# Replanned step orders on four engines in a two-layer gated block (autocorrelation, product-key experts, rope attention, mixture of experts)

**Profiler page.** How to read it: one execution, slowest core, us unless ns; L and a number is a source line. 1 busy time by engine, 2 the same in 40 slices (tenths; PEclk the granted TensorE clock), 3 DMA queues, 4 the chain that set the end, 5 groups by cost and what they waited for, 6 DMA issues and landing times.

```text
span 409.1 us, 8601 instructions
## 1 busy us (share of the span) xinstructions
PE 370.1 (90%) x3104; PEld 299.5 (73%) x3104; DVE 300.3 (73%) x1223; ACT 203.8 (50%) x409; POOL 106.3 (26%) x243
## 2 busy tenths in 40 slices
PE   8989989898778777778999997989999999999996
PEld 6978765578756554556877986878778877788996
DVE  5899789899878999669998658999316762253554
ACT  2553456630031025339477543846873699735521
POOL 5810203032360005322512537341142400020000
PEclk9998999975598888999899999999999999999999
DMA  7970000000022000000000000000000000000000
GB/s 236 358 293 0 2 2 3 0 2 2 1 76 105 2 2 2 1 2 0 2 2 2 2 0 2 2 14 2 2 0 2 2 15 1 2 2 6 8 0 15
DMA packets 6009, 11.96 MB, mean 29 GB/s; under 512 B 1870, under 2 KB 4430, under 8 KB 5455
## 3 DMA queue, kind: packets, MB, share of 16 engines
q1 hardware_dynamic: 5966, 11.41, 7.8%
HBM read 10.89 MB, written 0.52 MB: 28 GB/s over the span
## 4 chain that ended last, share of the span: by engine, by line
PE 63%; DVE 26%; ACT 5%; issue 4%; POOL 2%; DVEq 0%; ACTq 0%; POOLq 0%
PE ps L1266 60%; DVE Xb L1108 5%; DVE mx L1172 4%; DVE tix L1002 2%; DVE Y L1098 1%; ACT probs L724 1%; PE ps L1548 1%; PE ps L1607 1%; DVE pk L1029 1%; POOL Sb L491 1%; DVE top L995 1%; DVE HDb L1123 1%; DVE HDb L1131 1%; DVE Gb L952 1%; ACT L625 1%
## 5 line engine op out<-in xcount | busy, mean ns | idle before, releaser
L1266 PE MATMUL ps<-dnb,Sb 128*128 128x128 f32 x448 | 56.0, 277 | 3.0 <-DVE xnb L1230 1.5
L1266 PEld LDWEIGHTS ps<-dnb,Sb 128*128 128x128 f32 x448 | 53.4, 192 | 7.0 <-issue 3.3
L1266 PEld LDWEIGHTS ps<-Y,Xb 128*128 128x128 f16 x640 | 44.2, 166 | 13.1 <-issue 6.4
L1266 PE MATMUL ps<-Y,Xb 128*128 128x32 f16 (+1 forms) x640 | 47.0, 239 | 5.7 <-DVE Sb L1128 2.5
L625 ACT ACT_TABLE_LOAD x37 | 47.5, 1283 | 0.7
L529 ACT ACTIVATE Sb<-ps 128x256 f32<-128x256 f32 (+2 forms) x54 | 26.5, 493 | 39.1 <-PE ps L1266 21.8
L767 ACT ACTIVATE Sb<-ps 128x256 f32<-128x256 f32 x84 | 31.2, 381 | 28.8 <-PE ps L1266 28.7
L1266 PE MATMUL ps<-ctxTb,sb_guT 128*128 128x256 f32 x168 | 43.2, 393 | 0.6 <-ACT ctxTb L529 0.6
L1266 PE MATMUL ps<-Xb,sb_guT 128*128 128x256 f32 x168 | 40.9, 384 | 0.0
L1108 DVE TENSOR_TENSOR Xb<-elT,grid 128x2048 f16<-128x2048 f16 x32 | 39.7, 1262 | 0.9 <-PE ps L1266 0.7
L1172 DVE TENSOR_REDUCE mx<-ps 128x8 f32<-128x2048 f32 x16 | 36.6, 2289 | 4.0 <-PE ps L1266 3.9
(11 more groups left out here) (291 smaller groups left out, 665.9 us busy)
## 6 DMA issues: line engine op xcount, KB each, us to landing
sb_guT<-in_guT SPq DMA_DIRECT2D x1, 2688.0 KB
dnb<-in_dn SPq DMA_DIRECT2D x1, 1792.0 KB
simb<-in_w_q SPq DMA_DIRECT2D x1, 1024.0 KB, 5.6
simb<-in_w_qT SPq DMA_DIRECT2D x1, 1024.0 KB, 7.3
Gb<-in_dft SPq DMA_DIRECT2D x2, 256.0 KB, 3.2
Gb<-in_ctx SPq DMA_DIRECT2D x1, 512.0 KB, 3.7
sb_x<-in_x SPq DMA_DIRECT2D x1, 512.0 KB, 5.4
sb_downT<-in_downT SPq DMA_DIRECT2D x1, 512.0 KB, 8.6
```

Source lines behind the costliest of these rows:

```text
L1266: return pe.matmul(o, l, r, start=start, stop=stop)
```

**Old kernel.**

| | us |
|---|---|
| median of 3 runs | 413.35 |
| lowest, highest | 411.04, 415.65 |
| the profiled execution, its time | 410.87 |
| its span | 409.1 |
| TensorE matmuls busy | 370.1 |
| VectorE busy | 300.3 |
| ACT busy | 203.8 |
| GpSimd busy | 106.3 |

**Reference program.**

```python
x = x + tanh(g_xattn[0]) * L0_xattn(layernorm(x), ctx, ctx)   # autocorrelation, top 5 delays per head
x = x + tanh(g_ffn[0])   * L0_ffn(layernorm(x))               # product keys, below
x = x + tanh(g_xattn[1]) * L1_xattn(layernorm(x), ctx)        # rope, 16 heads of 8, softmax attention over 256 keys
x = x + tanh(g_ffn[1])   * L1_ffn(layernorm(x))               # below

# L0_ffn, per token and head (8 heads, 2 x 32 keys, 1024 experts)
sx, ix = top_k(sim[0], 8); sy, iy = top_k(sim[1], 8)
scores, pk = top_k(all 64 sums sx + sy, 8); indices = (ix * 32 + iy)[pk]
h = softmax(scores) * gelu(x @ down_embed[indices].T)
out = sum over heads and picks of h * up_embed[indices]

# L1_ffn (8 experts, inner size 336)
probs = softmax(x @ router_w.T); k = argmax(clip(actor(x))) + 1
scores = probs where their rank < k, else 0
out = sum over e of scores[e] * ((silu(x @ gate_w[e].T) * (x @ up_w[e].T)) @ down_w[e].T)
```

**Patch.** The four lists of ORDER from the first lookup to the last store are written anew. No step is added or left out, and no function is touched; where ACT's list changes between functions at other places, the helper's table loads move with it. Cut from the diff, with the parts that lie at the start of the lists:

```diff
     "pe": """
-pick0.0 block0.11 pick0.1 onehots0.0 block0.12 like0.4 like0.5 block0.13 block0.14 block0.15 token0.0 token0.1 token0.2 token0.3 token0.4 token0.5 token0.6 token0.7 mix0.0 pick1.0 pick1.1 onehots1.0 like0.6 like0.7
-turn_20.0 query0.0 warm0.3 turn_q0.0 token1.0 by_query0.0 warm0.4 token1.1 token1.2 by_query0.1 token1.3
-by_query0.2 warm0.5 token1.4 by_query0.3 token1.5 warm0.6 neg_max0.0 token1.6 score0.0 score0.1 token1.7 value0.0
-score0.2 value0.1 mix1.0 score0.3 value0.2 value0.3 out_turn0.0 warm0.7 turn_21.0 attend0.0 query1.0 project0.0
-pick2.0 pick2.1 onehots2.0 warm0.8 turn_q1.0 by_query1.0 turn_30.0 gate0.0 gate0.1 route10.0 by_query1.1 gate0.2 token2.0 route20.0
-by_query1.2 token2.1 gate0.3 gate0.4 gate0.5 by_query1.3 gate0.6 token2.2 down0.0 gate0.7 neg_max1.0 token2.3 gate0.8
...
+like0.4 block0.11 pick0.0 pick0.1 onehots0.0 block0.12 block0.13 like0.5 block0.14 like0.6 token0.0 token0.1 block0.15
+token0.2 token0.3 token0.4 token0.5 token0.6 token0.7 mix0.0 pick1.0 pick1.1 onehots1.0 like0.7 turn_20.0 query0.0
+warm0.3 warm0.4 turn_q0.0 token1.0 by_query0.0 warm0.5 warm0.6 by_query0.1 token1.1 by_query0.2 token1.2 by_query0.3
+warm0.7 token1.3 warm0.8 neg_max0.0 token1.4 score0.0 token1.5 score0.1 value0.0 token1.6 score0.2 token1.7 value0.1
+score0.3 mix1.0 value0.2 value0.3 out_turn0.0 turn_21.0 attend0.0 query1.0 project0.0 turn_q1.0 pick2.0 by_query1.0
+pick2.1 onehots2.0 turn_30.0 by_query1.1 route10.0 gate0.0 gate0.1 route20.0 gate0.2 gate0.3 gate0.4 by_query1.2
+gate0.5 down0.0 by_query1.3 gate0.6 gate0.7 token2.0 neg_max1.0 gate0.8 score1.0 token2.1 gate0.9 score1.1 value1.0
...
     "act": """
-soft0.0 soft0.1 block0.9 block0.10 block0.11 onehots0.0 block0.12 like0.4 like0.5 block0.13 block0.14 block0.15
-soft1.0 soft1.1 onehots1.0 like0.6 like0.7 norms1_b0.0 turn_20.0 turn_q0.0 half1.0 half1.1 soft2.0 half1.2 half1.3 half1.4
...
+soft0.0 soft0.1 block0.9 block0.10 onehots0.0 block0.11 like0.4 block0.12 like0.5 soft1.0 block0.13 block0.14
+block0.15 soft1.1 like0.6 onehots1.0 norms1_b0.0 like0.7 turn_20.0 turn_q0.0 half1.0 half1.1 half1.2 half1.3
...
     "dve": """
-weight0.0 weight0.1 best1.0 groups0.0 place0.0 place0.1 where1.0 weigh0.0 place0.2 place0.3 weigh0.1 best1.1
-place0.4 weigh0.2 weigh0.3 place0.5 where1.1 weigh0.4 place0.6 weigh0.5 place0.7 pair1.0 pair1.1 weigh0.6 weigh0.7
-weight1.0 weight1.1 best2.0 norms10.0 where2.0 groups1.0 rope0.0 place1.0 pair2.0 weigh1.0 place1.1 place1.2 max0.0
-weigh1.1 place1.3 place1.4 weigh1.2 max0.1 weigh1.3 best2.1 max0.2 place1.5 weigh1.4 max0.3 weigh1.5 neg_max0.0
-place1.6 where2.1 weigh1.6 place1.7 weight2.0 weigh1.7 pair2.1 best3.0 weight2.1 norms11.0 best3.1 pair3.0 attend0.0
-where3.0 rope1.0 norms30.0 groups2.0 max1.0 place2.0 place2.1 max1.1 route20.0 weigh2.0 max1.2 place2.2 place2.3
-weigh2.1 max1.3 weigh2.2 neg_max1.0 rank0.0 gather0.0 place2.4 place2.5 gather0.1 weigh2.3 where3.1 weigh2.4 place2.6
...
+weight0.0 weight0.1 best1.0 groups0.0 place0.0 place0.1 pair1.0 place0.2 weigh0.0 place0.3 weigh0.1 where1.0 weigh0.2
+place0.4 place0.5 weigh0.3 best1.1 place0.6 weigh0.4 place0.7 weigh0.5 where1.1 weigh0.6 weigh0.7 pair1.1 weight1.0
+weight1.1 norms10.0 best2.0 where2.0 groups1.0 rope0.0 place1.0 place1.1 place1.2 max0.0 weigh1.0 max0.1 weigh1.1
+max0.2 weigh1.2 place1.3 max0.3 neg_max0.0 place1.4 weigh1.3 place1.5 weigh1.4 pair2.0 place1.6 weigh1.5 place1.7
+weigh1.6 best2.1 weigh1.7 where2.1 pair2.1 norms11.0 weight2.0 attend0.0 best3.0 rope1.0 norms30.0 weight2.1 max1.0
+groups2.0 max1.1 route20.0 place2.0 max1.2 place2.1 max1.3 neg_max1.0 place2.2 weigh2.0 rank0.0 gather0.0 weigh2.1
+place2.3 pair3.0 weigh2.2 gather0.1 place2.4 weigh2.3 place2.5 gather0.2 best3.1 place2.6 weigh2.4 pair3.1 weigh2.5
...
     "pool": """
-look_a0.1 cands1.0 look_a1.0 cands1.1 gap1.0 gap1.1 look_a1.1 norms10.0 cands2.0 look_a2.0 gap2.0 look_a2.1
-cands2.1 gap2.1 cands3.0 norms11.0 addb0.0 cands3.1 norms30.0 times0.0 times0.1 addb1.0 times0.2 times0.3
...
+look_a0.1 cands1.0 cands1.1 look_a1.0 gap1.0 look_a1.1 gap1.1 norms10.0 cands2.0 gap2.0 look_a2.0 cands2.1 addb0.0
+look_a2.1 gap2.1 norms11.0 norms30.0 times0.0 times0.1 times0.2 cands3.0 times0.3 times0.4 times0.5 times0.6 times0.7
...
```

More of the change, by code:

```diff
@@ L66 @@
-pick2.0 pick2.1 onehots2.0 warm0.8 turn_q1.0 by_query1.0 turn_30.0 gate0.0 gate0.1 route10.0 by_query1.1 gate0.2 token2.0 route20.0
-by_query1.2 token2.1 gate0.3 gate0.4 gate0.5 by_query1.3 gate0.6 token2.2 down0.0 gate0.7 neg_max1.0 token2.3 gate0.8
-score1.0 down0.1 score1.1 value1.0 token2.4 score1.2 value1.1 token2.5 score1.3 value1.2 token2.6 down0.2 gate0.9
-value1.3 gate0.10 gate0.11 token2.7 down0.3 gate0.12 out_turn1.0 gate0.13 gate0.14 attend1.0 mix2.0 down0.4 gate0.15
-project1.0 pick3.0 pick3.1 onehots3.0 gate0.16 gate0.17 down0.5 turn_22.0 gate0.18 query2.0 gate0.19 gate0.20 turn_q2.0 down0.6
@@ L71 @@
[L71 to L80, removed]
@@ L81 @@
-gate3.13 down3.2 down3.3 gate3.14 gate3.15 down3.4 gate3.16 gate3.17 gate3.18 gate3.19 down3.5 gate3.20 down3.6
+like0.4 block0.11 pick0.0 pick0.1 onehots0.0 block0.12 block0.13 like0.5 block0.14 like0.6 token0.0 token0.1 block0.15
+token0.2 token0.3 token0.4 token0.5 token0.6 token0.7 mix0.0 pick1.0 pick1.1 onehots1.0 like0.7 turn_20.0 query0.0
+warm0.3 warm0.4 turn_q0.0 token1.0 by_query0.0 warm0.5 warm0.6 by_query0.1 token1.1 by_query0.2 token1.2 by_query0.3
+warm0.7 token1.3 warm0.8 neg_max0.0 token1.4 score0.0 token1.5 score0.1 value0.0 token1.6 score0.2 token1.7 value0.1
@@ new lines @@
+score0.3 mix1.0 value0.2 value0.3 out_turn0.0 turn_21.0 attend0.0 query1.0 project0.0 turn_q1.0 pick2.0 by_query1.0
+pick2.1 onehots2.0 turn_30.0 by_query1.1 route10.0 gate0.0 gate0.1 route20.0 gate0.2 gate0.3 gate0.4 by_query1.2
+gate0.5 down0.0 by_query1.3 gate0.6 gate0.7 token2.0 neg_max1.0 gate0.8 score1.0 token2.1 gate0.9 score1.1 value1.0
+token2.2 down0.1 token2.3 down0.2 gate0.10 token2.4 score1.2 value1.1 gate0.11 gate0.12 token2.5 score1.3 value1.2
+token2.6 down0.3 token2.7 value1.3 gate0.13 gate0.14 out_turn1.0 gate0.15 down0.4 mix2.0 attend1.0 gate0.16 gate0.17
@@ new lines @@
+project1.0 pick3.0 pick3.1 onehots3.0 down0.5 gate0.18 gate0.19 turn_31.0 turn_22.0 gate0.20 route11.0 query2.0
+gate1.0 down0.6 turn_q2.0 route21.0 gate1.1 by_query2.0 token3.0 down0.7 by_query2.1 gate1.2 gate1.3 token3.1
+by_query2.2 token3.2 gate1.4 gate1.5 by_query2.3 down1.0 token3.3 gate1.6 neg_max2.0 gate1.7 gate1.8 score2.0 gate1.9
+down1.1 token3.4 down1.2 score2.1 token3.5 value2.0 token3.6 value2.1 gate1.10 token3.7 gate1.11 score2.2 mix3.0
+score2.3 gate1.12 value2.2 gate1.13 down1.3 gate1.14 turn_23.0 value2.3 query3.0 down1.4 turn_q3.0 gate1.15
@@ new lines @@
+out_turn2.0 by_query3.0 gate1.16 attend2.0 gate1.17 project2.0 by_query3.1 gate1.18 gate1.19 down1.5 by_query3.2
+turn_32.0 gate1.20 down1.6 gate2.0 by_query3.3 route12.0 gate2.1 route22.0 gate2.2 neg_max3.0 down1.7 score3.0 gate2.3
+down2.0 gate2.4 score3.1 value3.0 gate2.5 gate2.6 down2.1 gate2.7 gate2.8 value3.1 score3.2 down2.2 gate2.9 gate2.10
+value3.2 score3.3 gate2.11 down2.3 value3.3 gate2.12 out_turn3.0 gate2.13 gate2.14 attend3.0 gate2.15 project3.0
+gate2.16 down2.4 gate2.17 down2.5 gate2.18 turn_33.0 gate2.19 down2.6 gate2.20 route13.0 gate3.0 gate3.1 down2.7
@@ L82 @@
+gate3.2 route23.0 gate3.3 gate3.4 gate3.5 gate3.6 gate3.7 down3.0 gate3.8 gate3.9 down3.1 gate3.10 gate3.11 gate3.12
+gate3.13 down3.2 gate3.14 down3.3 gate3.15 gate3.16 down3.4 down3.5 gate3.17 gate3.18 gate3.19 gate3.20 down3.6
 down3.7
@@ L84 @@
     "act": """
-soft0.0 soft0.1 block0.9 block0.10 block0.11 onehots0.0 block0.12 like0.4 like0.5 block0.13 block0.14 block0.15
-soft1.0 soft1.1 onehots1.0 like0.6 like0.7 norms1_b0.0 turn_20.0 turn_q0.0 half1.0 half1.1 soft2.0 half1.2 half1.3 half1.4
-half1.5 neg_max0.0 half1.6 prob0.0 prob0.1 prob0.2 half1.7 keep0.0 prob0.3 prob0.4 prob0.5 keep0.1 soft2.1 prob0.6
-prob0.7 keep0.2 keep0.3 norms1_b1.0 turn_21.0 attend0.0 onehots2.0 turn_q1.0 norms3_b0.0 turn_30.0 silu0.0 route10.0
-silu0.1 half2.0 silu0.2 route20.0 silu0.3 silu0.4 half2.1 half2.2 silu0.5 silu0.6 silu0.7 neg_max1.0 half2.3 prob1.0
@@ L90 @@
[L90 to L99, removed]
@@ L100 @@
-silu3.5 silu3.6 silu3.7 route23.0 silu3.8 silu3.9 silu3.10 silu3.11 silu3.12 silu3.13 silu3.14 silu3.15 silu3.16
-silu3.17 silu3.18 silu3.19 silu3.20
+soft0.0 soft0.1 block0.9 block0.10 onehots0.0 block0.11 like0.4 block0.12 like0.5 soft1.0 block0.13 block0.14
+block0.15 soft1.1 like0.6 onehots1.0 norms1_b0.0 like0.7 turn_20.0 turn_q0.0 half1.0 half1.1 half1.2 half1.3
+neg_max0.0 half1.4 prob0.0 prob0.1 half1.5 prob0.2 prob0.3 keep0.0 half1.6 prob0.4 half1.7 prob0.5 prob0.6 prob0.7
+soft2.0 keep0.1 keep0.2 keep0.3 norms1_b1.0 turn_21.0 attend0.0 soft2.1 turn_q1.0 norms3_b0.0 onehots2.0 turn_30.0
@@ new lines @@
+route10.0 silu0.0 silu0.1 silu0.2 silu0.3 silu0.4 route20.0 silu0.5 silu0.6 half2.0 silu0.7 neg_max1.0 prob1.0 prob1.1
```

(42 more changed lines are left out.)

**Outcome.** Change in run time: -2.7%.

The changed kernel takes 400.04 us (median of 4 runs, 399.99 to 400.10), against 412.2 us for the kernel before (4 runs, 409.16 to 415.65): a ratio of 0.973, 95% interval 0.967 to 0.979. Executions that took over 1.5% more than the shortest of the same kernel are left out of the ratios in this document, not out of the medians. The profiled execution took 399.99 us with a span of 398.1 us. TensorE's matmuls are busy 371.1 us, as before (370.1), so the span lost idle time of TensorE: 39.0 us before (409.1 - 370.1), 27.0 us now.

A forecast was written before the change was run, and what follows sets the result against it. VectorE bounds up to image 0's attention, TensorE from about 200 us. Some 7.5 us moved, about 2 for mix0.0, less 3 idle: some 6 sooner; less 1, 413.35 - 5 gives about 408 us, range 401.5 to 414.5.

The forecast's parts named there:

- the mechanism ahead of the gates: Up to the attention of image 0: VectorE work moved behind max0.3 starts the gates sooner, attend0.0 some 6 us earlier.
- nothing could be gained behind the start of the gates: From about 200 us: gates and tokens fill TensorE, busy 19.59 of 20 us, and no order can shorten that.
- VectorE sets the pace during the maxima: Up to the attention of image 0: VectorE busy 9.90 of 10 us between 140 and 150 us, TensorE idling 2 us.
- about 7.5 us of its work: Pair with part of its maxima, best2.1, two places and two weighs move from ahead of max0.3 to behind it.
- 3 us for new idle time: Between the maxima of image 0: one weigh of 0.8 us is less than by_query's 1.15 us; VectorE idles, 3 us off.
- mix0.0 was to come 2 us sooner: Ahead of mix0.0: pair1.1, moved behind the last weigh of image 0, brings mix0.0 forward by about 2 us more.
- attend0.0 was to come 6 us sooner: Attention of image 0: attend0.0, at 172.52 us before, comes some 6 us sooner, and the gates with it.
- The strongest way to the other side: Postponed lookup reaches image 2's tokens late: 6 us gain lost, 3 us idle remain, about 416 us; slower by over 1%: 0.15.
- 1 us taken off for the postponed steps: Under TensorE's full stage: moved steps return where VectorE is itself busy 18.27 of 20 us, costing 1 us.

**Why the prediction was wrong.**

The forecast was 408 us, 5 less than before; measured were 400.0 against 412.2 us, outside its range, which ended at 401.5. The direction and the mechanism ahead of the gates were right. The claim that nothing could be gained behind the start of the gates was wrong, and the gain ahead of it was put too low.

The main cause of the outcome: VectorE's work of lookup and token placement, 7.7 us of it, was taken out of the stage of the maxima of image 0, in which VectorE sets the pace and TensorE waits for it. It went into the stage of the scores behind, and room was made there by sending lookup of later images further on, part of it as far as the gates. Between the start of mix0.0 and the start of turn_30.0, after which the gates fill TensorE, the time fell from 78.9 to 67.2 us. With the old order of the attention of image 0 put back alone it was 77.4 us again, and the kernel took 406.9 us. Part of that loss is a lower granted clock (0.79 in the maxima and scores against 1.00), but VectorE alone was busy 23.8 us of the maxima's 24.0, against a whole stage of 17.4 us in the changed kernel. With two of VectorE's moved lookup steps alone put back ahead of the last maximum, 3.6 us of the stretch came back, at least 2.7 of them VectorE's own time. The second cause, 4.1 us, is the order behind turn_30.0 (last point below).

Point by point:

- VectorE sets the pace during the maxima: right. It was busy 23.8 of 24.0 us there before. Moving about 7.5 us of its work behind the maxima, less 3 us for new idle time, was to gain 4.5 us; the stage became 6.6 us shorter. At least 5.2 of them are the order's (24.0 us at a granted clock of 0.86 before, 18.8 us at 0.82 with the new order). The work moved was 7.7 us, as forecast. The 3 us for new idle time were too many: VectorE was idle 0.2 us in the stage before and 1.3 us after, two waits of 0.48 us among it. The forecast counted one weigh between two maxima, but between the third and the fourth a place stands too, and VectorE doesn't wait there.
- mix0.0 was to come 2 us sooner, as one pair of image 1 moved behind the tokens of image 0. The sign was right, the size about 1.3 us: TensorE's wait for VectorE just ahead of mix0.0 fell from 1.85 to 0.52 us, and with the steps ahead of mix0.0 alone put back in their old order it was 1.78 us. In the profiled execution of the changed kernel mix0.0 came 4.8 us later all the same, since the granted clock was at the lower level from 54.8 to 68.4 us, in code ahead of the change; that cost 6 to 7 us (110.1 against 103.2 us for the same order).
- attend0.0 was to come 6 us sooner; by the profiled pair it came 5.0 us sooner (172.52 and 167.53), but that agreement is chance. Measured from mix0.0, out_turn0.0 just ahead of it came 9.8 us sooner where the forecast had 4.5. It was too low by 2 us for the way from mix0.0 to turn_q0.0 and 1.1 for the scores, which the forecast didn't count, besides the 2 us of the maxima. For these two lengths order and clock are not told apart (0.76 and 0.92 before, 0.83 and 1.00 after).
- Between out_turn0.0 and turn_30.0 the forecast had nothing; the trace shows 1.9 us. VectorE didn't give them: the rope of image 1 ended 4.6 us after the start of attend0.0 in both kernels. About 1.1 us fits the new order of TensorE's own list, in which a wait of 1.11 us for ACT went away; for the rest no run gives a cause. This stage is a trap that the change avoided: four lookup steps of VectorE put ahead of that rope made it 9.6 us longer.
- The strongest way to the other side, postponed lookup that reaches the tokens of image 2 late, didn't happen: behind turn_30.0 the longest wait of TensorE up to 290 us is 0.44 us, and none is for a token step.
- The step that failed: "From about 200 us, gates and tokens fill TensorE, and no order can shorten that", and with it 1 us taken off for the postponed steps. From turn_30.0 to the end TensorE was busy 214.0 us before and 213.7 after, but it also stood idle 10.8 us before, and 7.0 after. The stretch became 4.1 us shorter, where the forecast had it 1 us longer. One window of 20 us with 19.59 busy was taken for the whole stretch; the trace of the kernel before has less in two later ones (start:end, length, then busy us of TensorE):

```profile
240.00:260.00 20.00, 17.92 (x158) 15.06 (x156) 15.02 (x27) 9.81 (x26) 11.34 (x15) 1.00 0.00 1
260.00:280.00 20.00, 18.31 (x160) 15.55 (x159) 18.60 (x34) 11.26 (x29) 6.58 (x9) 1.00 0.03 8
```

The four waits that vanished, 3.9 us together, stood behind 240 us: for rope, for a multiplication of GpSimd, for a gather and for the negated maxima of image 2. They came back with the same lengths, 0.81, 1.27, 1.06 and 0.74 us, when the order behind the gates was put back, in a kernel that had longer stalls besides and took 418.6 us. With everything from attend0.0 of image 0 to the start of image 3's attention put back, three of them came back at their old length, and the stretch took 225.4 us, against 224.9 before and 220.7 in the changed kernel. They stayed away when the gates started later than before (187.6 us, with the attention of image 0 put back) but the order behind them was the new one.

In the sum of the profiled pair: +4.8 to mix0.0, -2.0, -6.6, -1.1 and -1.9 to turn_30.0, -4.1 behind it, together -11.0 us of the span. Without the clock stretch near 55 us, it would be nearer 17; that is worked out (11.0 plus 6), not measured, as all four runs of the changed kernel lay within 0.1 us of 400.0. What was left open: which of the many moves behind the gates closed which of the four waits, how much of the shorter scores is clock, and why the way from mix0.0 to turn_q0.0 became 2.0 us shorter.
